# A graph-attention layer on one core: the first eight groups' K and V are made from gathered rows of x

**Profiler page.** One profiled execution on the slowest core, in us unless ns is written; L12 is line 12 of the kernel. 1 busy time (PEld: TensorE's weight loads), 2 busy tenths in 40 slices (PEclk: granted clock), 3 DMA queues, 4 the chain that ended last, 5 costly groups with the idle time before them and its releaser, 6 DMA issues.

```text
span 2247.0 us, 41037 instructions
## 1 busy us (share of the span) xinstructions
PE 1861.4 (83%) x10714; PEld 1602.9 (71%) x10714; DVE 1714.0 (76%) x3710; ACT 795.2 (35%) x1852; POOL 1630.7 (73%) x1698
## 2 busy tenths in 40 slices
PE   7788888888888878988888887887888888788886
PEld 6667777677767767767777776776777777677675
DVE  4677778777777787787777878778777877877776
ACT  2333333333333333343333333334333333333326
POOL 0577777777777777777777777777777777777755
PEclk9767667777666676676767767768667676776668
DMA  9866666666666766666766676666666676666654
GB/s 329 284 199 199 196 199 199 205 192 205 199 202 186 211 196 202 200 200 197 210 193 204 192 209 196 186 204 204 202 194 204 192 205 198 201 188 204 195 202 115
DMA packets 251360, 455.06 MB, mean 203 GB/s; under 512 B 98078, under 2 KB 105583, under 8 KB 250457
## 3 DMA queue, kind: packets, MB, share of 16 engines
q1 hardware_dynamic: 171473, 235.83, 34.3%
q0 software_dynamic: 79728, 217.82, 33.4%
HBM read 423.48 MB, written 29.98 MB: 202 GB/s over the span
## 4 chain that ended last, share of the span: by engine, by line
POOL 49%; issue 19%; PE 16%; DVE 9%; DMA 5%; DVEq 1%; ACT 1%; SPq 0%; POOLq 0%; ACTq 0%
POOL ring L502 49%; PE agg_ps L738 5%; DMA ring<-kv_rows,src_t 4%; PE eh_ps L730 3%; PE aux_ps L750 3%; PE agg_ps L740 2%; DVE kq L1021 2%; DVE ssum L1024 2%; DVE ring L886 1%; DVE kq L1015 1%; PE qe_ps L721 1%; PE agg_ps L672 1%; DVE z_live L983 1%; PE qe_ps L672 1%; DVEq L963 1%
## 5 line engine op out<-in xcount | busy, mean ns | idle before, releaser
L502 POOL DMA_INDIRECT ring<-kv_rows,src_t x1661 | 1593.4, 959 | 521.3 <-issue 496.3
L730 PE MATMUL eh_ps<-we_sb,ea 128*128 128x128 f32 x3328 | 669.9, 365 | 212.4 <-DVE kq L1021 203.6
L730 PEld LDWEIGHTS eh_ps<-we_sb,ea 128*128 128x128 f32 x3328 | 595.4, 268 | 234.3 <-issue 144.1
L738 PEld LDWEIGHTS agg_ps<-onehot,ring 128*128 128x128 f32 x3328 | 566.4, 257 | 176.9 <-issue 151.6
L738 PE MATMUL agg_ps<-onehot,ring 128*128 128x42 f32 x3328 | 580.4, 338 | 133.8 <-DVE ring L886 133.3
L576 ACT ACTIVATE qe_ps<-sclip 128x32 f32<-128x32 f32 x416 | 83.6, 201 | 1343.0 <-DVE sclip L1026 1329.8
L1015 DVE TENSOR_TENSOR kq<-ring,qe_ps 128x512 f32<-128x512 f32 x416 | 282.5, 679 | 349.2 <-DMA ring<-kv_rows,src_t 204.2
L1021 DVE TENSOR_TENSOR kq<-kq,eh_ps 128x512 f32<-128x512 f32 x416 | 286.0, 687 | 70.4 <-DVE kq L1015 30.3
L571 ACT ACTIVATE ohT<-ohT,ones 126x512 bf16<-126x512 bf16 x416 | 300.2, 722 | 13.5
L569 ACT ACTIVATE ohT<-rel_wide,minus_w 126x512 bf16<-126x512 bf16 x416 | 294.9, 709 | 12.6 <-DMA rel_wide<-rel_rows 12.6
L1024 DVE TENSOR_REDUCE ssum<-kq 128x32 f32<-128x512 f32 x416 | 285.3, 686 | 14.3
(11 more groups left out here) (115 smaller groups left out, 871.3 us busy)
## 6 DMA issues: line engine op xcount, KB each, us to landing
ea<-in_edgeT SPq DMA_DIRECT2D x416, 256.0 KB
rel_wide<-rel_rows SPq DMA_DIRECT2D x208, 256.0 KB, 4.1
ring<-kv_rows,src_t POOLq DMA_INDIRECT x1661
q_win<-q_rows SPq DMA_DIRECT2D x416, 31.5 KB
kv_rows<-ring SPq DMA_DIRECT2D x24, 512.0 KB, 9.8
q_rows<-q_st SPq DMA_DIRECT2D x27, 360.0 KB
ring<-in_xT SPq DMA_DIRECT2D x12, 512.0 KB, 7.4
xq<-in_xT SPq DMA_DIRECT2D x25, 240.0 KB, 3.1
```

What stands on the lines that cost most here:

```text
L502: pool.indirect_dma_start(out=kv[:, s, j, :], out_offset=None, in_=kv_rows, in_offset=bass.IndirectOffsetOnAxis(ap=src_t[:, n * TILES + j: ...
L730: last = pe.matmul(eh_ps[s % 2][:, j * P:(j + 1) * P], ea[:, s % EARS, j * P:(j + 1) * P], we_sb[:, :], start=True, stop=True)
L738: pe.matmul(msg_ps[s % 2], kv[:, s, j, D:KV], onehot[:, s % 8, j, :], start=(j == 0), stop=(j == TILES - 1))
```

**Timings so far.**

| what | before |
|---|---|
| time, median of 3 (lowest to highest) | 2244.92 us (2243.16 to 2246.96) |
| the profiled execution: its own time, its span | 2248.86 us, 2247.0 us |
| TensorE matmul, busy | 1861.4 us (83%) |
| VectorE, busy | 1714.0 us (76%) |
| ScalarE, busy | 795.2 us (35%) |
| GpSimd, busy | 1630.7 us (73%), of it 1593.4 us in L502, the gathers |
| granted TensorE clock, mean | 0.709 of full speed |
| DMA engines, mean of the span | 203 GB/s |
| chain that ended last | GpSimd 49%, issue 19%, TensorE 16%, VectorE 9%, DMA 5% |

**Task.**

```python
Q, K, V = ((x @ W).reshape(N, 8, 16) for W in (WQ, WK, WV))
Eh = (edge_attr @ WE).reshape(-1, 8, 16)
score = exp(clip((K[src] * Q[dst] / 4 * Eh).sum(-1, keepdims=True), -5, 5))
wV = segment_sum(V[src] * score, dst, N)
Z  = segment_sum(score, dst, N)
h  = x + wV / (Z + 1e-6)
h  = (h - h.mean(0)) * rsqrt(h.var(0) + 1e-5) * gamma + beta
return layernorm(x + h)
```

**Modification.** The first 32 columns of `src` are loaded first. GpSimd at once gathers rows of `x` (512 B) for groups 0 to 7 (`LIFT = 8`) into their rooms of `ring`; the setup's chunks of `kv_rows` use the other 8 rooms (12 before). When the setup is over, TensorE turns those rows, ScalarE copies them to SBUF, TensorE multiplies by `w_kv`, ScalarE and VectorE copy K and V back into the rooms. Group n now has room (n + 8) mod 16. `kv_rows` gathers begin with group 8. The moves and the subtraction for `rel_rows` go from SyncE and VectorE to GpSimd, in between its gathers. The shift of `z_live` adds a PSUM zero to it instead of copying it. The late x goes to other rooms accordingly; one addition of the last part is cut in two.

```diff
         @block.sync
+            sp.dma_start(src_t[:, 0:LIFT * TILES], src[:, 0:LIFT * TILES]).then_inc(idx_landed[0], 16)
...
-                if c == 9:
-                    sp.wait_ge(setup_step, 5)
-                    sp.dma_start(first_row.rearrange("(a g) -> a g", a=1), first_t[0:1, :]).then_inc(first_moved, 16)
-                if c == 11:
-                    sp.wait_ge(first_moved, 16)
-                    sp.dma_start(first_r[:, :], first_row.rearrange("(p q) -> p q", q=TILES)).then_inc(first_moved, 16)
-                if c == 18:
-                    sp.wait_ge(rel_made, 1)
-                    sp.dma_start(rel_rows.rearrange("(p q) e -> p (q e)", q=TILES), rel_r).then_inc(rel_stored, 16)
...
-            sp.wait_ge(rel_stored, 16)
+            sp.wait_ge(rel_moved, 64)
         @block.gpsimd
+            def lift(g, landed):
+                for j in range(TILES):
+                    pool.indirect_dma_start(
+                        out=kv[:, room_of(g), j, 0:D], out_offset=None, in_=x,
+                        in_offset=bass.IndirectOffsetOnAxis(ap=src_t[:, g * TILES + j:g * TILES + j + 1], axis=0),
+                    ).then_inc(landed, 16)
...
+            pool.wait_ge(idx_landed[0], 16)
+            for g in range(4):
+                lift(g, kv_landed[room_of(g)])
+            pool.wait_ge(x_landed[len(LOADS) - 1], 16)
+            nc.gpsimd.dma_start(dst_r, dst_rows.rearrange("(p q) e -> p (q e)", q=TILES)).then_inc(rel_moved, 16)
+            pool.wait_ge(setup_step, 5)
+            pool.wait_ge(rel_moved, 16)
+            nc.gpsimd.dma_start(first_row.rearrange("(a g) -> a g", a=1), first_t[0:1, :]).then_inc(rel_moved, 16)
+            lift(4, kv_landed[room_of(4)])
+            pool.wait_ge(rel_moved, 32)
+            nc.gpsimd.dma_start(first_r[:, :], first_row.rearrange("(p q) -> p q", q=TILES)).then_inc(rel_moved, 16)
+            lift(5, kv_landed[room_of(5)])
+            pool.wait_ge(rel_moved, 48)
...
+            nc.gpsimd.tensor_tensor(by_group, by_group, wide, ALU.subtract).then_inc(rel_made, 1)
             pool.wait_ge(rel_made, 1)
+            nc.gpsimd.tensor_copy(rel_r, dst_r).then_inc(rel_made, 1)
+            pool.wait_ge(rel_made, 2)
+            nc.gpsimd.dma_start(rel_rows.rearrange("(p q) e -> p (q e)", q=TILES), rel_r).then_inc(rel_moved, 16)
+            for g in range(6, LIFT):
+                lift(g, kv_landed[room_of(g)])
             nc.gpsimd.memset(z_live[0:ZROWS], 0.0).then_inc(z_moved, 1)
...
-            for n in range(HEAD):
+            for n in range(LIFT, LIFT + HEAD):
                 gather(n)
             strays(pool, lambda: None, stray_gathers, strays_over)
-            for n in range(HEAD, NG):
+            for n in range(LIFT + HEAD, NG):
                 gather(n)
         @block.scalar
+            def lift_copy(g):
+                act.wait_ge(lift_turned, g + 1)
+                if g >= 2:
+                    act.wait_ge(proj_ready, 2 * (CHUNKS + g - 1))
+                nc.scalar.copy(lift_x[g % 2], lift_t[g % 2][:, :]).then_inc(lift_copied, 1)
+
+            def lift_keep(g):
+                act.wait_ge(proj_ready, 2 * (CHUNKS + g) + 1)
+                rows = kv[:, room_of(g), 0:2, :].rearrange("p j d -> p (j d)")
+                nc.scalar.copy(rows, lift_ps[g % 2][0][:, :]).then_inc(proj_low, 1)
         @block.tensor
+            def lift_turn(g):
+                pe.wait_ge(kv_landed[room_of(g)], 16 * TILES)
+                if g >= 2:
+                    pe.wait_ge(lift_copied, g - 1)
+                for j in range(TILES):
+                    last = pe.transpose(lift_t[g % 2][:, j * P:(j + 1) * P], kv[:, room_of(g), j, 0:D], ident[:, :])
+                last.then_inc(lift_turned, 1)
+
+            def lift_project(g):
+                pe.wait_ge(lift_copied, g + 1)
+                for half in range(2):
+                    if g >= 2:
+                        pe.wait_ge((proj_low, proj_high)[half], CHUNKS + g - 1)
+                    for j in (2 * half, 2 * half + 1):
+                        last = pe.matmul(lift_ps[g % 2][half][:, (j % 2) * KV:(j % 2 + 1) * KV], lift_x[g % 2][:, j * P:(j + 1) * P], w_kv[:, :], start=True, stop=True)
+                    last.then_inc(proj_ready, 1)
+
+            lift_turn(0)
+            for g in range(LIFT):
+                if g + 1 < LIFT:
+                    lift_turn(g + 1)
+                lift_project(g)
+            pe.wait_ge(proj_low, CHUNKS + LIFT)
+            pe.wait_ge(proj_high, CHUNKS + LIFT)
         @block.vector
-                    wide = first_r[:, :].unsqueeze(2).to_broadcast([RP, TILES, EG])
-                    nc.vector.tensor_tensor(rel_r.rearrange("p (q e) -> p q e", q=TILES), dst_r.rearrange("p (q e) -> p q e", q=TILES), wide, ALU.subtract).then_inc(rel_made, 1)
...
-                nc.vector.tensor_copy(z_live[0:ZROWS, :, 0:BLK], z_live[0:ZROWS, :, BLK:2 * BLK]).then_inc(z_moved, 1)
+                nc.vector.tensor_tensor(z_live[0:ZROWS, :, 0:BLK], z_live[0:ZROWS, :, BLK:2 * BLK], none(BLK), ALU.add).then_inc(z_moved, 1)
...
-                nc.vector.tensor_copy(z_live[0:ZROWS, :, BLK:ZW - BLK], z_live[0:ZROWS, :, 2 * BLK:ZW]).then_inc(z_moved, 1)
+                nc.vector.tensor_tensor(z_live[0:ZROWS, :, BLK:ZW - BLK], z_live[0:ZROWS, :, 2 * BLK:ZW], none(ZW - 2 * BLK), ALU.add).then_inc(z_moved, 1)
```

More of the change, by code:

```diff
@@ L11 @@
 HEAD = 3
+LIFT = 8
 NB = 512
@@ L52, in build @@
     PIECE = TILES * KV
+    ROOM0 = SLOTS - LIFT
     PIECES = -(-N // PIECE)
@@ L55, in build @@
     assert D == P and NG % SLOTS == 0 and ROWS <= P and NT == src.shape[1] and LASTB <= NB and (N - (CHUNKS - 1) * NB) % TILES == 0
-    assert REACH + WIN <= 2 * BLK and NX == (TURNS + 1) * BLK and PIECES + 2 < SLOTS and LASTB % TILES == 0
+    assert REACH + WIN <= 2 * BLK and NX == (TURNS + 1) * BLK and 0 < PIECES - LIFT < ROOM0 - 1 and LASTB % TILES == 0
     with ExitStack() as ctx:
@@ L84, in build @@
         places_ps = [agg_ps[b][:, 256:256 + WIN] for b in range(2)]
+        zero_ps = spare_ps[0:ZROWS, 0:TILES]
         in_ps = agg_ps[0][0:1, 320:321]
@@ L148, in build @@
         mid_i = ring[:, (SLOTS - 2) * PIECE + NG:(SLOTS - 2) * PIECE + 2 * NG].bitcast(I32)
-        KVB = 12
+        KVB = ROOM0
         RP = NG // TILES
@@ L153, in build @@
         first_r = sb("first_r", [RP, TILES], I32)
-        xT_late = ring
+        lift_x = [xs[:, :], z_wide[:, :, :].rearrange("p q d -> p (q d)")]
+        lift_t = [spare_ps, aux_ps]
+        lift_ps = [qe_ps, eh_ps]
+        x_low = ring[:, ROOM0 * PIECE:SLOTS * PIECE]
+        x_high = ring[:, 0:(PIECES - LIFT) * PIECE]
         y_one = ea[:, 0:4, :]
@@ L160, in build @@
         PAIRS = TURNS // 2
-        o_rows = ring[:, (SLOTS - 2) * PIECE:SLOTS * PIECE].rearrange("p (s j d) -> p s j d", s=4, j=TILES)
+        o_rows = ring[:, (ROOM0 - 2) * PIECE:ROOM0 * PIECE].rearrange("p (s j d) -> p s j d", s=4, j=TILES)
         ident_zero = sem("ident_zero")
@@ L196, in build @@
         kv_landed = [sem(f"kv_landed{s}") for s in range(SLOTS)]
+        lift_turned = sem("lift_turned")
+        lift_copied = sem("lift_copied")
         onehot_done = sem("onehot_done")
-        rows_landed = sem("rows_landed")
-        first_moved = sem("first_moved")
+        rel_moved = sem("rel_moved")
         rel_made = sem("rel_made")
-        rel_stored = sem("rel_stored")
         rel_landed = [sem(f"rel_landed{s}") for s in range(RELS)]
@@ L281, in group, with room_of, late @@
             return t + (u + k) // SLOTS, (u + k) % SLOTS, t * SLOTS + u + k
+        def room_of(s):
+            return (s + ROOM0) % SLOTS
+        def late(lo, hi):
+            cut = LIFT * PIECE
+            return x_low[:, lo:hi] if hi <= cut else x_high[:, lo - cut:hi - cut]
         def early(n, count):
@@ L339, in _ @@
                     sp.dma_start(first_t[:, :], first.rearrange("(a g) -> a g", a=1).to_broadcast([P, NG])).then_inc(ends_landed, 16)
[L340 to L343, removed]
+            sp.dma_start(src_t[:, LIFT * TILES:NT], src[:, LIFT * TILES:NT]).then_inc(idx_landed[1], 16)
             sp.dma_start(gam[:, :], gamma.rearrange("(d a) -> d a", a=1)).then_inc(gb_landed, 16)
@@ L448, in _ @@
                 lo, hi = u * PIECE, min(N, (u + 1) * PIECE)
-                sp.dma_start(xT_late[:, lo:hi], xT[:, lo:hi]).then_inc(late_landed[u], 16)
+                sp.dma_start(late(lo, hi), xT[:, lo:hi]).then_inc(late_landed[u], 16)
             for k in range(TURNS):
@@ L485, in strays_over @@
                 pool.wait_ge(st_stored, 16)
-            pool.wait_ge(rel_made, 1)
+                for g in range(LIFT):
+                    lift(g, st_gathered)
+            pool.wait_ge(idx_landed[0], 16)
[11 more added lines that the diff above has]
+            pool.wait_ge(rel_moved, 48)
+            wide = first_r[:, :].unsqueeze(2).to_broadcast([RP, TILES, EG])
+            by_group = dst_r.rearrange("p (q e) -> p q e", q=TILES)
```

(67 more changed lines are left out.)

**After the run.** The kernel now needs 1.5% less time.

The kernel with the change takes 2212.99 us (median of 4 runs, 2211.79 to 2213.53) beside 2245.94 us before (median of 4): a ratio of 0.9853, 95% interval 0.9842 to 0.9865, 33 us less. The profiled execution after took 2211.79 us with a span of 2209.9 us, 37.1 us less than the profiled one before, which was slower than its four timed runs.

The account below looks back on a forecast made before the run. The prediction took GpSimd's unbroken row of 1661 gathers to set the pace between setup and tail. Its terms, -40 for the gathers, +7 for the later start and -5 for the shift, gave -38 us: 2207 us, range 2190 to 2240.

Parts of the forecast that it names:

- 32 x 1.26 = 40 us: GpSimd's row of `kv_rows` gathers: 32 gathers leave it at 1.26 us each, 40 us less.
- The later start, +7 us: Setup: GpSimd's own chain of new work puts the first `kv_rows` gather at 82 us, 7 us later.
- The shift by a PSUM zero, -5 us: Shift of `z_live`: gathers beside it no longer take 1.72 us instead of 0.95; up to 20 us, 5 counted.
- The tail, counted as unchanged,: From the last gather to the end of the span: 73 us, with no term in the sum.
- The lift itself: Lifted groups in the setup: some 3 us a group, first group some 25 us later, at no cost given the engines' slack.
- The way to the other side: Engines behind the gathers stay at 5.05 us a group as TensorE's clock falls: about 2265 us; slower in all had chance 0.14.

**Why the prediction was right, and where its terms were not.**

The main cause: GpSimd gathers without a pause (never more than 0.32 us between two gathers in the trace after) and everything else fits behind it, and the change took 32 of its 1661 gathers away. Its row, from the first start of a `kv_rows` gather to the last, went from 2098.6 to 2058.9 us. With everything of the change but the lift the kernel took 2245.25 us, 0.9994 of before (0.9985 to 1.0004); against that kernel, whose gathers take as long as those of the change, the row is 37.8 us shorter. The prediction named this and its price, 32 x 1.26 = 40 us; the row lost 39.7 us.

That the sum came out so near is luck. Behind the 40 us two of its terms were too pessimistic, the setup by some 8 us and the shift by 8 to 14. Longer gathers, some 16 us that the prediction didn't have, and a longer tail, 3.3 us, took that back: -38 us were forecast, and the span lost 37.1 us.

*The later start, +7 us.* The prediction put the first `kv_rows` gather at 82 us; it came at 74.1, 0.7 us earlier than before. The step that failed added GpSimd's new work at full length to the setup of before. Most of it ran where GpSimd had stood idle: 16 gathers of x by 24 us, and eight more while the list of places was on its way out and back. VectorE's wait of 11.3 us for that list, behind which TensorE had stood as well, was gone. With no group lifted the row began at 67.5 us, 7.3 us earlier than before, and GpSimd waited 7.2 us there for the last store of `kv_rows`; with four it began at 71.5 us, with eight at 74.1. So the lift itself does cost 6.6 us of setup, near the 7 of the prediction; what the prediction left out is the 7.3 us that the rest of the change gave.

*The shift by a PSUM zero, -5 us.* The mechanism was right and the size off. Alone in the kernel before, the shift made the row 18.6 us shorter (the time 0.9945 of before); the copies put back into the change made it 13.2 us longer. The prediction had allowed up to 20 and counted 5, since not every shift need hit a gather. In the trace of before all 26 did: one gather of over 1.1 us beside each, together 17 us above the median; in the change no gather beside a sum took longer than 0.97 us. The Trainium skill has the mechanism in "SBUF — State Buffer", section "SBUF: two separate sides": while VectorE copies float32 within SBUF, GpSimd is locked out of a port the two share and can't write descriptors. The trace agrees: at the first shift 1.72 us for the gather beside the copy, where others took 0.95, and 0.96 us beside the sum with the zero.

*Not foreseen: each gather 10 ns longer.* The median is 957 ns after and 947 before. Over 1629 gathers that is 16 us, about what the shift gave, so the step of the row stayed at 1.265 us. This is why half the lift (2209.77 us) was as fast as the whole: with four groups lifted a gather took 946 ns, and the 16 gathers more in the row cost little more than those 11 ns on each of 1645. Neither the shift (946 ns with it alone in the kernel before) nor the lift by itself (957 ns with none) makes the difference, and one or two more instructions ahead of the gathers didn't undo it. Its cause is open.

*The tail, counted as unchanged,* grew by 3.3 us. With copies in place of the sums with the zero it was 2.6 us shorter, and with the sums alone in the kernel before 3.5 us longer, so most of it is the longer shift: the last one comes 15 us before the last gather, and from there the chain runs through VectorE up to the last group. The chain of the change at that point (start us, us, what):

```profile
2118.30 2.08 DVE z_live L1060
2120.40 0.98 DVE z_live L1062
2121.84 1.67 DVE z_live L1064
2123.53 0.70 DVE kq L1101
...
2145.84 1.91 PE agg_ps L818 x8
2147.75 0.71 PE agg_ps L820 x2
```

*The lift itself* was put at 3 us a group and a first group 25 us later; it took 2.17 us a group, and the first sum came 3.4 us later (92.2 us, before 88.8). TensorE's granted clock was at the upper of its two levels in this stretch (0.98 of full speed from 70 to 90 us, with TensorE busy 93% of it; 0.67 before, busy 37%).

*The way to the other side*, engines behind the gathers that can't use their slack since TensorE's clock falls as it is kept busier, did not come about: the granted clock was 0.735 in the mean, 0.709 before. The rows don't show such a rule either. In the row before, stretches of 40 us lie between a clock of 0.62 with TensorE busy 93% and 0.85 with 74%, which leaves open what follows what; in the setup before it was granted 1.00 from 20 to 40 us, busy 99%. VectorE's wait for gathers fell from 204.2 to 75.5 us, so the engines behind the gathers had slack and used it. They used it early. VectorE waited for no gather before 700 us; these are its waits from 490 to 890 us (us in all, times, longest), before and after:

```profile
DVE kq L1015 <- DMA ring<-kv_rows,src_t: 38.6, 33, 2.3
...
DVE kq L1101 <- DMA ring<-kv_rows,src_t: 4.2, 7, 1.3
```

So the lead of eight groups was worked off by some 800 us, and from there the gathers held the other engines up again. So the end followed the gathers, and the shorter row counted in full.

The sum on the spans: -40.4 for 32 gathers at the step of before, +0.7 for that step (by estimate -16 from the shift, the mean of 18.6 and 13.2, and +17 from the longer gathers), -0.7 for the setup and +3.3 for the tail are -37.1 us. The medians of the runs differ by 33 us, since the profiled execution before lay 2.9 us above its median and the one after 1.2 us below.

**What to carry to other kernels.**

Where one engine issues without a pause from setup to tail, cut the span at its first and last issue: what leaves this row is gained at its step, as long as the engines behind work off the lead before the end (eight groups took them some 800 us here). Work for that engine which fits into its idle setup costs less than its length; look up what it stood waiting for before adding it to a chain. After such a change compare the median of the remaining instructions too: 10 ns on each of 1629 was worth as much as 13 of them. And compare two kernels with the same median where you want to know what one part is worth.

**What the runs showed of the hardware.**

A VectorE copy of 32 x 1920 float32 within SBUF held up the indirect gather that GpSimd issued beside it (1.72 us where others took 0.95), and so in all 26 turns of the trace before; the sum of the same numbers with a broadcast PSUM zero took VectorE 2.13 us and held up none. The two copies a turn cost GpSimd's row 13 to 19 us.

The same indirect gather of 128 rows of 1 KB took 946 to 947 ns in three of the kernels and 957 to 960 ns in five, for nearly every one of the some 1630 to 1660 in a run, and the shortest moved likewise (942 and 952 ns). With two more instructions ahead of them it was the 960. Gathers of 512 B rows cost GpSimd about the same and did not follow the two levels: their median was 954 ns in the change and 952 ns with half the lift, where those of 1 KB took 946.
